# Local attention: masks written by ScalarE, and mixing of unit u−2 ahead of unit u's scores

## The chip, the cores and the metric

One Trainium2 chip, one of its cores. The metric is the device time of one execution in microseconds, the median of the runs. Lower is better.

## What is computed

The reference takes x (4 batches x 512 positions x 128), normalises it, and forms x + s · silu(f). Here s is a causal relu attention with 8 heads, and f is a mixture of local attention and routed attention. Only the local attention is touched by the change:

```python
qkv = xn @ w_qkv.T                      # 16 heads of 64
q = q * cos + rotate_half(q) * sin      # and k alike
bk = look_around(win(k))                # windows of 64: the one before, and the own
allow = (kpos >= 0) & (kpos <= qpos) & (qpos - kpos <= W)
sim = einsum('bhnqd,bhnkd->bhnqk', bq, bk) * DIM_HEAD ** (-0.5)
sim = where(allow, sim, NEG)
attn = softmax(sim); out = einsum('bhnqk,bhnkd->bhnqd', attn, bv)
out = out @ w_lo.T
```

A routed part follows it: for each of 7 windows and 2 groups tokens are chosen, gathered, and attended to.

## The kernel before

Every engine has a program of its own, written out by hand, and semaphores join them. There is no scheduler: each engine does its instructions in the order in which they stand. Three stages follow each other: the causal attention with the routing beside it (to about 250 us), the local attention (about 250 to 487 us), the routed attention (to the end).

The local attention runs over 32 units, `NU`: 4 batches times 8 pairs of heads. A unit covers 512 positions, two heads in the two halves of the partitions. For unit u:

- TensorE, `b_project(s)` (L894): step s gives queries (s even) or keys (s odd) of two units, into PSUM banks 0 and 1.
- VectorE, `b_rope(s)` (L1745): two products with cos and sin, into `rc` and `rs`. GpSimd, `add(s)` (L641): joins them in `rot` with two additions. SyncE, `place` (L535): 16 transfers for each pair of units bring `rot` into `qkT`, in four groups of four.
- TensorE, `b_scores(u)`: four matmuls of an identity with the mask (L976) write 0 or −1e30 into banks 4 and 5, then 32 matmuls (16 with the second head) add the scores (L992, `start=False`).
- VectorE, `b_max(u)` (L1778): row maxima. ScalarE, `b_exp(u, h)` (L1388): exponentials with row sums, into `pB`. VectorE, `b_norm(u, h)` (L1784, L1786): scales them by the reciprocal of the sum.
- TensorE, `b_turn_probs(u)` (L1004): transposes them into banks 2 and 3. ScalarE, `b_probs(u)` (L1395): copies them to `pTB`.
- TensorE, `b_values(u)` (L966): values of the pair into bank 2. ScalarE, `b_valued(u)` (L1406): copies them to `vB`. GpSimd, `shifted(u)` (L648, a drain L649, L650, a drain L651): copies them, moved by one window, to `vS`.
- TensorE, `b_mix(u)` (L1018): probabilities times values, into bank 6, when `vS_in` says that the shift is done. ScalarE, `b_mixed(u)` (L1402): copies to `axB`. TensorE, `b_out(u)` (L1031): the output projection, summed over the 8 pairs in bank 7; after each batch ScalarE's `b_local` (L1414) takes it out.

Two buffers each hold `pB`, `vB`, `vS`, `axB`, `rot` and `qkT`, taken in turn. TensorE's loop over u does scores u, turn u−1, out u−2, mixing u−1, values u+1, projection u+4. VectorE's does maximum u, scaling u, rope u+4, and is the same in both kernels:

```python
for u in range(NU):
    b_max(u)
    b_norm(u, 0)
    b_norm(u, 1)
    ...
    if u + 4 < NU:
        b_rope(u + 4)
```

GpSimd's turn u is shift u+1, add u+4, and then, for u below 4, eight comparisons that build the picks (`pick_columns`, L660), and for u from 4 to 23 one gather (`gather`, L667, an indirect DMA that GpSimd itself writes out). In the last two iterations TensorE does `pick_queries` (L1043). Behind the loop TensorE turns the last unit and begins the routed stage.

Of the kernel before, what the change touches and what calls it, by code (L numbers as in the profile page):

```python
# [21 lines left out]
DH = 64  # L22
H = 16
PAIRS = H // 2
W = 64
# [88 lines left out]
def build(nc, dram, out):  # L114
    ctx = ExitStack()
    with ctx:
# [245 lines left out]
        max_in = sem("max_in")  # L362
        exp_in = sem("exp_in")
        norm_in = sem("norm_in")
        pT_out = sem("pT_out")
        pT_in = sem("pT_in")
        ax_out = sem("ax_out")
# [209 lines left out]
        def _(pool):  # L577
# [108 lines left out]
            pool.wait_ge(s_rows, 16)  # L686
            pool.wait_ge(w_in, W_W2C + 8)
            for u in range(NU):
                if u + 1 < NU:
                    shifted(u + 1)  # L690
                if u + 4 < NU:
                    add(u + 4)
                if u < B:
                    pick_columns(u)
                if u == B:
                    pool.wait_ge(xs0_in, 1)
                    pool.dma_start(k0rows, XS0.rearrange("p j b c -> p (j b c)")).then_inc(keys0_saved, 16)
                    pool.wait_ge(chosen_in, 1)
                if B <= u < B + B * KV_SETS:
                    gather(0, (u - B) // KV_SETS, 1 + (u - B) % KV_SETS)  # L700
# [48 lines left out]
        def _(pe):  # L749
# [208 lines left out]
            def b_values(u):  # L958

                b, p = divmod(u, PAIRS)  # L960
                if u == 0:
                    pe.wait_ge(sT_in, UNITS - 1)
                if u >= 2:
                    pe.wait_ge(pT_in, 2 * (u - 1))
                for k in range(BLK):
                    t = pe.matmul(ps[:, 2, k * P:(k + 1) * P], xlnT[:, b, k * P:(k + 1) * P],  # L966
                                  wv[:, p, :], start=True, stop=True)
                t.then_inc(vB_out, 1)

            def b_scores(u):  # L970

                if u > 0:
                    pe.wait_ge(exp_in, 2 * u)
                for h, odd in ((0, 0), (1, 1), (0, 1), (1, 0)):
                    rows = slice(DH * h, DH * (h + 1))
                    pe.matmul(ps[W * odd:W * (odd + 1), 4 + h, :], identb[rows, rows],  # L976
                              (windowb if odd == h else windowx)[rows, :], start=True, stop=True)
                j, a = divmod(u, 2)
                for qk in range(2):
                    pe.wait_ge(qk_placed[qk][a], PLACED * (j + 1))  # L980
                qT, flat = qkT[:, j % 2, 0, a, :], qkT[:, j % 2, 1, a, :]
                kT = flat.rearrange("p (r i t) -> p r i t", r=2, t=W)
                for i in range(BLK):
                    for h, odd in ((0, 0), (1, 1), (0, 1), (1, 0)):
                        rows = slice(DH * h, DH * (h + 1))
                        w = 2 * i + odd
                        if odd or i == 0:
                            keys = kT[rows, :, i, :]
                        else:
                            keys = flat[rows, W * i:W * (i + 4)].rearrange("p (c t) -> p c t", t=W)[:, 0:4:3, :]  # L990
                        to = ps[W * odd:W * (odd + 1), 4 + h, i * P:(i + 1) * P]
                        t = pe.matmul(to.rearrange("p (c t) -> p c t", t=W), qT[rows, W * w:W * (w + 1)], keys,  # L992
                                      start=False, stop=True, skip_group_check=True)
                        if i == BLK - 1:
                            t.then_inc(sim_out[h], 1)

            def b_turn_probs(u):
                pe.wait_ge(vB_in, min(u + 2, NU))
                if u > 0:
                    pe.wait_ge(pT_in, 2 * u)  # L1000
                for h in range(2):
# [64 lines left out]
            pe.wait_ge(s_bf, 1)  # L1066
            pe.wait_ge(s_late, 16 * N_LATE)
            for u in range(NU):
                b_scores(u)
                if u > 0:  # L1070
                    b_turn_probs(u - 1)
                if u > 1:
                    b_out(u - 2)
                if u > 0:
                    b_mix(u - 1)
                if u + 1 < NU:
                    b_values(u + 1)
                if u + 4 < NU:
                    b_project(u + 4)
                elif u + 2 >= NU:  # L1080
                    at = 2 * (u + 2 - NU)
                    pick_queries(at)
                    pick_queries(at + 1)
            end = NU - 1


            pe.wait_ge(exp_in, 2 * NU)
# [192 lines left out]
        def _(act):  # L1280
# [101 lines left out]
            def b_exp(u, h):  # L1382
# [6 lines left out]
                                       bias=nmB[:, u % 2, at:at + 1], accum_out=rsB[:, u % 2, at:at + 1])  # L1389
                t.then_inc(exp_in, 1)  # L1390

            def b_probs(u):
                for h in range(2):
                    act.wait_ge(pT_out, 2 * u + h + 1)
# [24 lines left out]
            for j in range(W2C_IN_A, 8):  # L1419
                weights(W_W2C + j, 6 + j % 2)  # L1420
            for u in range(NU):
                if u > 0:
                    b_probs(u - 1)
                b_exp(u, 0)
                b_exp(u, 1)
                if u > 0:
                    b_mixed(u - 1)
                if u + 1 < NU:
                    b_valued(u + 1)
                if u > 1 and u % PAIRS == 1:  # L1430
                    b_local(u // PAIRS - 1)
            end = NU - 1
# [61 lines left out]
            def last_exps(b):  # L1494
                act.wait_ge(res_in, b - 1)
                for hf in range(2):
                    half2 = slice(2 * hf, 2 * hf + 2)
                    act.wait_ge(y_ready, b + 1 + hf)
                    act.activation(eN[:, b % 2, half2], yN[:, b % 2, half2], ACT.Tanh).then_inc(e_ready, 1)

            b_probs(end)
            expanded(0, 0)
            null_logits(2)
# [496 lines left out]
```

## Time and profile before

| | us |
|---|---|
| median of 3 runs | 720.5 |
| the runs | 718.66, 720.5, 722.19 |
| span of the profiled execution | 723.5 |
| TensorE busy (share of the span) | 682.9 (94%) |
| VectorE busy | 484.8 (67%) |
| ScalarE busy | 406.2 (56%) |
| GpSimd busy | 258.2 (36%) |
| TensorE's granted clock, mean | 0.990 |

No time of the profiled execution other than its span is given; it is 3.0 us over the median. PE is TensorE, PEld its weight loads, DVE VectorE, ACT ScalarE, POOL GpSimd, SP SyncE; a q behind a name means its sequencer. "L1786" is line 1786 of the kernel. A row of a timeline gives start and duration in us, and in brackets how long the engine was idle before and what ended that; "xN" merges N instructions, each of which is counted to its own end, so that rows of TensorE overlap a little. "issue" is a wait for nothing that the profile shows.

### The profile page before, as it was taken

The page shows a single profiled execution, that of the slowest core. Times are in us where ns is not written, and L with a number is a line of the kernel's source. Part 1 is how long each engine was busy: PE and PEld are TensorE (multiplying, and loading weights), DVE is VectorE, ACT ScalarE, POOL GpSimd, SP SyncE. Part 2 cuts the span into 40 slices and gives each one's busy share as a digit, 9 for nine tenths or more (in the row PEclk, how much of TensorE's full clock was granted, in tenths as well). Part 3 has the DMA queues.
Part 4 walks back from the last instruction along what each step waited for, and adds up shares of the span by engine and source line. Part 5 has one row for each costly group of instructions (what it writes and reads, how often), then busy time and mean ns, then how long its engine had stood idle before and what let it go on. Part 6 is the DMA issues. An engine that isn't in the chain of part 4 may idle for free.

```text
span 723.5 us, 16674 instructions
## 1 busy us (share of the span) xinstructions
PE 682.9 (94%) x5792; PEld 546.4 (76%) x5792; DVE 484.8 (67%) x1041; ACT 406.2 (56%) x1488; POOL 258.2 (36%) x382
## 2 busy tenths in 40 slices
PE   4899999999999989999999999999899999999895
PEld 3677888887887666777777877788688788788674
DVE  6533333338888578877777777667778778877663
ACT  3354444442222466577667767767666766756751
POOL 2130000000000479767676767313545344333110
PEclk9999999999999999999999999999899999999999
DMA  8802000000000232233333333312656455545432
GB/s 252 323 1 65 1 0 0 0 0 0 0 0 1 59 90 60 78 90 78 95 83 86 83 84 86 86 38 74 194 175 197 154 171 168 159 143 166 132 108 67
DMA packets 66617, 65.97 MB, mean 91 GB/s; under 512 B 12368, under 2 KB 52400, under 8 KB 65904
## 3 DMA queue, kind: packets, MB, share of 16 engines
q1 hardware_dynamic: 60320, 45.90, 23.1%
q0 software_dynamic: 6224, 19.14, 7.5%
q8 instruction: 40, 0.66, 0.4%
q14 instruction: 33, 0.27, 0.1%
HBM read 29.50 MB, written 18.61 MB: 66 GB/s over the span
## 4 chain that ended last, share of the span: by engine, by line
PE 59%; POOL 10%; issue 9%; POOLq 8%; DVE 6%; ACT 4%; SPq 1%; DMA 1%; DVEq 1%; ACTq 0%
PE ps L833 10%; PE ps L845 9%; PE ps L1160 7%; PE ps L1094 6%; POOLq L649 6%; PE ps L1144 6%; PE ps L1135 6%; PE ps L820 4%; PE ps L814 4%; POOL early L641 3%; POOL stage L667 3%; ACT stage L1388 2%; POOLq L651 2%; POOL stage L648 2%; POOL early L660 2%
## 5 line engine op out<-in xcount | busy, mean ns | idle before, releaser
L1456 ACT ACTIVATE early<-ps,nmC 128x128 f32<-128x128 f32 (+1 forms) x224 | 77.7, 360 | 57.0 <-DVE nmC L1853 55.0
L641 POOL TENSOR_TENSOR early<-stage 128x512 f32<-128x512 f32 x64 | 86.5, 1373 | 54.9 <-DVE stage L1745 39.8
L1388 ACT ACTIVATE stage<-ps,nmB 128x128 f32<-128x128 f32 x256 | 90.2, 381 | 19.7 <-DVE nmB L1778 18.7
L845 PE MATMUL ps<-stage 128*128 128x128 f32 (+2 forms) x448 | 86.1, 321 | 1.2 <-DVE stage L1639 1.2
L833 PE MATMUL ps<-stage,early 128*128 128x128 f32 (+2 forms) x448 | 87.0, 323 | 0.0
L833 PEld LDWEIGHTS ps<-stage,early 128*128 128x128 f32 x448 | 65.9, 193 | 24.5 <-issue 15.5
L845 PEld LDWEIGHTS ps<-stage 128*128 128x128 f32 x448 | 65.5, 191 | 12.1 <-issue 1.9
L1634 DVE COPY stage<-ps 128x512 f32<-128x512 f32 x32 | 22.1, 692 | 70.5 <-PE ps L820 70.1
L1333 ACT ACTIVATE stage<-ps 128x512 f32<-128x512 f32 x64 | 31.4, 491 | 65.2 <-PE ps L833 65.2
L1395 ACT ACTIVATE stage<-ps 128x512 f32<-128x512 f32 x64 | 35.3, 595 | 49.7 <-PE ps L1004 49.7
L603 POOL COPY gscr<-early 128x128 f32 (+1 forms) x8 | 2.4, 295 | 169.3 <-PE ps L814 169.2
L894 PE MATMUL ps<-early 128*128 128x512 f32 x128 | 60.7, 597 | 0.3 <-DVE stage L1745 0.2
L1786 DVE TENSOR_TENSOR stage<-stage,riB 128x512 f32<-128x512 f32 x64 | 55.1, 861 | 4.8
L1094 PEld LDWEIGHTS ps<-early,G 128*128 128x128 f32 x256 | 47.3, 192 | 14.0 <-issue 5.3
L1094 PE MATMUL ps<-early,G 128*128 128x224 f32 x256 | 55.9, 362 | 1.4 <-ACT stage L1438 1.4
L1388 ACT ACTIVATION_READ_ACCUMULATOR stage<-ps,nmB 128x1 f32 x256 | 56.5, 221 | 0.0
L1850 DVE TENSOR_REDUCE nmC<-ps 128x4 f32<-128x512 f32 (+1 forms) x56 | 35.9, 640 | 28.0 <-PE ps L1135 28.0
L1160 PE MATMUL ps<-early,W2C 128*128 128x224 f32 x256 | 51.5, 355 | 1.6 <-DVE pnT L1888 0.9
L1160 PEld LDWEIGHTS ps<-early,W2C 128*128 128x128 f32 x256 | 47.3, 190 | 3.6 <-ACT early L1468 3.6
L1456 ACT ACTIVATION_READ_ACCUMULATOR early<-ps,nmC 128x1 f32 x224 | 46.0, 205 | 0.0
L1745 DVE TENSOR_TENSOR stage<-ps,cos 128x1024 f32<-128x1024 f32 x32 | 39.0, 1218 | 9.8 <-PE ps L894 8.6
L1328 ACT ACTIVATE stage<-ps 128x512 f32<-128x512 f32 x32 | 19.1, 597 | 46.6 <-PE ps L814 46.6
(217 smaller groups left out, 1492.2 us busy)
## 6 DMA issues: line engine op xcount, KB each, us to landing
early<-early SPq DMA_DIRECT2D x256, 64.0 KB, 2.0
early<-prows SPq DMA_DIRECT2D x128, 64.0 KB, 2.1
prows<-stage POOLq DMA_DIRECT2D x24, 256.0 KB, 2.6
prows<-early POOLq DMA_DIRECT2D x24, 256.0 KB, 2.6
cos<-prows SPq DMA_DIRECT2D x64, 64.0 KB, 2.3
krows<-stage POOLq DMA_DIRECT2D x8, 320.0 KB, 2.7
stage<-krows SPq DMA_DIRECT2D x32, 80.0 KB, 2.4
x<-in_x SPq DMA_DIRECT2D x4, 256.0 KB, 3.8
```

Source lines behind the costliest of these rows:

```text
L641: pool.tensor_tensor(to, a, b, (ALU.subtract, ALU.add)[f]).then_inc(rot_in, 1)
L649: pool.drain()
L833: t = pe.matmul(ps[:, 4 + s, at:at + q1 - q0], xnT[:, b, m * P:(m + 1) * P], yT[:, b % 2, q0:q1], start=True, stop=True)
L845: t = pe.matmul(ps[:, b, q0:q1], vN[:, b % 2, m, :], simA[:, b % 2, s, at:at + q1 - q0], start=False, stop=False, skip_group_check=True)
L894: t = pe.matmul(bank(f), wqk[:, qk, f, p // 2, :], xlnT[:, b, :], start=True, stop=True)
L1094: t = pe.matmul(ps[:, s % 2, i * WQ * NQ:(i + 1) * WQ * NQ], G2[:, g * H + 2 * s + i, :], qsel[:, g, b, NQ:], start=True, stop=True)
L1135: t = pe.matmul(ps[:, 5 + n % 3, hg * P:hg * P + m].rearrange("p (h c) -> p h c", c=Q), U[it % 2][:, w, 4 * hg:4 * hg + 4, :].rearrange("p ...
L1144: pe.matmul(ps[:, 2 + n % 2, :], keys_of(it, w), mixing_of(n), start=True, stop=True).then_inc(cax_out, 1)
L1160: pe.matmul(ps[:, 4, 0:WQ * NQ], W2C[:, g * H + 4 * (i % 4) + i // 4, :], axC[:, i].rearrange("p w q -> p (w q)"), start=(i == 0), stop=False)
L1388: t = act.activation(pB[:, u % 2, at, :], ps[:, 4 + h, i * P:(i + 1) * P], ACT.Exp, bias=nmB[:, u % 2, at:at + 1], accum_out=rsB[:, u % 2, ...
L1456: act.activation(pC[:, n % 2, hg, 0:m], ps[:, 5 + k, hg * P:hg * P + m], ACT.Exp, bias=nmC[:, k, hg:hg + 1], accum_out=rsC[:, k, hg:hg + 1])
L1786: dve.tensor_tensor(pB[:, u % 2, at], pB[:, u % 2, at], riB[:, at].unsqueeze(2).broadcast_to([P, BLK, P]), ALU.mult).then_inc(norm_in, 1)
```

## The change

ScalarE writes the masks of the next unit into banks 4 and 5, by a copy of the f32 mask from SBUF, after unit u's exponentials; TensorE does so for unit 0 alone. A new semaphore `mask_in` releases the scores. TensorE's order in iteration u becomes mixing u−2, scores u, turn u−1, out u−2, projection u+4, values u. ScalarE's becomes mixed u−2, probabilities u−1, exponentials u, masks, valued u. GpSimd's shift moves from unit u+1 to unit u in turn u.

```diff
--- before.py
+++ after.py
@@ -362,6 +362,7 @@
         max_in = sem("max_in")
         exp_in = sem("exp_in")
         norm_in = sem("norm_in")
+        mask_in = sem("mask_in")
         pT_out = sem("pT_out")
         pT_in = sem("pT_in")
         ax_out = sem("ax_out")
@@ -686,8 +687,8 @@
             pool.wait_ge(s_rows, 16)
             pool.wait_ge(w_in, W_W2C + 8)
             for u in range(NU):
-                if u + 1 < NU:
-                    shifted(u + 1)
+                if u > 0:
+                    shifted(u)
                 if u + 4 < NU:
                     add(u + 4)
                 if u < B:
@@ -960,8 +961,8 @@
                 b, p = divmod(u, PAIRS)
                 if u == 0:
                     pe.wait_ge(sT_in, UNITS - 1)
-                if u >= 2:
-                    pe.wait_ge(pT_in, 2 * (u - 1))
+                if u > 0:
+                    pe.wait_ge(pT_in, 2 * u - 1)
                 for k in range(BLK):
                     t = pe.matmul(ps[:, 2, k * P:(k + 1) * P], xlnT[:, b, k * P:(k + 1) * P],
                                   wv[:, p, :], start=True, stop=True)
@@ -970,11 +971,12 @@
             def b_scores(u):
 
                 if u > 0:
-                    pe.wait_ge(exp_in, 2 * u)
-                for h, odd in ((0, 0), (1, 1), (0, 1), (1, 0)):
-                    rows = slice(DH * h, DH * (h + 1))
-                    pe.matmul(ps[W * odd:W * (odd + 1), 4 + h, :], identb[rows, rows],
-                              (windowb if odd == h else windowx)[rows, :], start=True, stop=True)
+                    pe.wait_ge(mask_in, 2 * u)
+                else:
+                    for h, odd in ((0, 0), (1, 1), (0, 1), (1, 0)):
+                        rows = slice(DH * h, DH * (h + 1))
+                        pe.matmul(ps[W * odd:W * (odd + 1), 4 + h, :], identb[rows, rows],
+                                  (windowb if odd == h else windowx)[rows, :], start=True, stop=True)
                 j, a = divmod(u, 2)
                 for qk in range(2):
                     pe.wait_ge(qk_placed[qk][a], PLACED * (j + 1))
@@ -995,7 +997,7 @@
                             t.then_inc(sim_out[h], 1)
 
             def b_turn_probs(u):
-                pe.wait_ge(vB_in, min(u + 2, NU))
+                pe.wait_ge(vB_in, u + 1)
                 if u > 0:
                     pe.wait_ge(pT_in, 2 * u)
                 for h in range(2):
@@ -1066,22 +1068,23 @@
             pe.wait_ge(s_bf, 1)
             pe.wait_ge(s_late, 16 * N_LATE)
             for u in range(NU):
+                if u > 1:
+                    b_mix(u - 2)
                 b_scores(u)
                 if u > 0:
                     b_turn_probs(u - 1)
                 if u > 1:
                     b_out(u - 2)
-                if u > 0:
-                    b_mix(u - 1)
-                if u + 1 < NU:
-                    b_values(u + 1)
                 if u + 4 < NU:
                     b_project(u + 4)
-                elif u + 2 >= NU:
+                if u > 0:
+                    b_values(u)
+                if u + 2 >= NU:
                     at = 2 * (u + 2 - NU)
                     pick_queries(at)
                     pick_queries(at + 1)
             end = NU - 1
+            b_mix(end - 1)
 
 
             pe.wait_ge(exp_in, 2 * NU)
@@ -1389,6 +1392,11 @@
                                        bias=nmB[:, u % 2, at:at + 1], accum_out=rsB[:, u % 2, at:at + 1])
                 t.then_inc(exp_in, 1)
 
+            def b_masks(u):
+                for h in range(2):
+                    act.wait_ge(exp_in, 2 * u + h + 1)
+                    act.activation(ps[:, 4 + h, :], windowf[:], ACT.Copy).then_inc(mask_in, 1)
+
             def b_probs(u):
                 for h in range(2):
                     act.wait_ge(pT_out, 2 * u + h + 1)
@@ -1419,14 +1427,16 @@
             for j in range(W2C_IN_A, 8):
                 weights(W_W2C + j, 6 + j % 2)
             for u in range(NU):
+                if u > 1:
+                    b_mixed(u - 2)
                 if u > 0:
                     b_probs(u - 1)
                 b_exp(u, 0)
                 b_exp(u, 1)
+                if u + 1 < NU:
+                    b_masks(u)
                 if u > 0:
-                    b_mixed(u - 1)
-                if u + 1 < NU:
-                    b_valued(u + 1)
+                    b_valued(u)
                 if u > 1 and u % PAIRS == 1:
                     b_local(u // PAIRS - 1)
             end = NU - 1
@@ -1498,6 +1508,7 @@
                     act.wait_ge(y_ready, b + 1 + hf)
                     act.activation(eN[:, b % 2, half2], yN[:, b % 2, half2], ACT.Tanh).then_inc(e_ready, 1)
 
+            b_mixed(end - 1)
             b_probs(end)
             expanded(0, 0)
             null_logits(2)
```

TensorE in the middle of the loop, where a projection of queries or keys has its turn (L976 the masks, L992 scores, L1004 turn, L1031 out, L1018 mixing, L966 values, L894 projection). Before, one iteration:

```order
L976 MATMUL ps<-windowb,identb 64x512 [waits exp_in]
L976 MATMUL ps<-windowb,identb 64x512
L976 MATMUL ps<-windowx,identb 64x512 x2
L992 MATMUL ps<-early 64x128 [waits k_placed_a,q_placed_a]
L992 MATMUL ps<-early 64x128 x15
L1004 MATMUL ps<-ident,stage 128x128 [waits norm_in,pT_in,vB_in]
...
L1031 MATMUL ps<-early,stage 128x128 [waits ax_in]
L1031 MATMUL ps<-early,stage 128x128 x3
L1018 MATMUL ps<-stage 64x64 [waits ax_in,vS_in,pT_in]
L1018 MATMUL ps<-stage 64x64 x15
L966 MATMUL ps<-early 128x128 [waits pT_in]
L966 MATMUL ps<-early 128x128 x3
L894 MATMUL ps<-early 128x512 [waits roped]
```

With the change (L1020 mixing, L994 scores, L1006 turn, L1033 out, L895 projection, L967 values):

```order
L1020 MATMUL ps<-stage 64x64 [waits ax_in,vS_in,pT_in]
L1020 MATMUL ps<-stage 64x64 x15
L994 MATMUL ps<-early 64x128 [waits k_placed_b,q_placed_b,mask_in]
L994 MATMUL ps<-early 64x128 x15
L1006 MATMUL ps<-ident,stage 128x128 [waits norm_in,pT_in,vB_in]
...
L1033 MATMUL ps<-early,stage 128x128 [waits ax_in]
L1033 MATMUL ps<-early,stage 128x128 x3
L895 MATMUL ps<-early 128x512 [waits roped]
L895 MATMUL ps<-early 128x512
L967 MATMUL ps<-early 128x128 [waits pT_in]
L967 MATMUL ps<-early 128x128 x3
```

The masks are gone, the mixing with its wait for `vS_in` stands ahead of the scores, and projection and values have changed places.

ScalarE at the same place. Before (L1395 probabilities, L1388 exponentials, L1402 mixed, L1406 valued):

```order
L1395 ACTIVATE stage<-ps 128x512 [waits pT_out] x2
L1388 ACTIVATE stage,rsB<-ps,nmB 128x128 [waits pT_out,max_in]
L1388 ACTIVATE stage,rsB<-ps,nmB 128x128 x3
L1388 ACTIVATE stage,rsB<-ps,nmB 128x128 [waits max_in]
L1388 ACTIVATE stage,rsB<-ps,nmB 128x128 x3
L1402 ACTIVATE stage<-ps 128x512 [waits out_done,ax_out]
L1406 ACTIVATE stage<-ps 128x512 [waits vB_out]
```

With the change (L1410 mixed, L1403 probabilities, L1391 exponentials, L1398 masks, L1414 valued):

```order
L1410 ACTIVATE stage<-ps 128x512 [waits out_done,ax_out]
L1403 ACTIVATE stage<-ps 128x512 [waits pT_out] x2
L1391 ACTIVATE stage,rsB<-ps,nmB 128x128 [waits pT_out,max_in]
L1391 ACTIVATE stage,rsB<-ps,nmB 128x128 x3
L1391 ACTIVATE stage,rsB<-ps,nmB 128x128 [waits max_in]
L1391 ACTIVATE stage,rsB<-ps,nmB 128x128 x3
L1398 ACTIVATE ps<-windowf 128x512 [waits exp_in] x2
L1414 ACTIVATE stage<-ps 128x512 [waits vB_out]
```

Two copies into PSUM come in behind the exponentials, and the copy of the mixing now stands at the iteration's start.

## Rows read from the trace of the kernel before

**Rows 1.** The page: span of the profiled execution.

```profile
span 723.5 us, 16674 instructions
```

**Rows 2.** The chain of work that ended last, 261 to 440 us, by line.

```profile
by line: issue 27.9%; POOLq L649 23.6%; POOL early L641 12.6%; POOL stage L667 10.0%; POOLq L651 7.9%; POOL stage L648 7.8%; POOL early L660 7.2%; DMA early<-early 1.1%; SPq L535 0.9%; POOLq L635 0.8%; PE ps L992 0.2%
```

**Rows 3.** Who waited for whom, GpSimd, 261 to 436 us.

```profile
POOL stage L650 <- issue: 34.8, 19, 3.1
...
POOL early L641 <- DVE stage L1745: 1.3, 1, 1.3
```

**Rows 4.** Timeline of TensorE over unit 13's iteration; columns start, duration, instruction, [idle].

```profile
346.37 0.40 PE L976 MATMUL ps<-windowb,identb 64*64 64x512 bf16 x2
...
346.61 1.04 PE L992 MATMUL ps<-early 64*64 64x128 f32 x32
...
349.50 1.15 PE L1018 MATMUL ps<-stage 128*64 128x64 f32 x32
...
350.58 1.16 PE L966 MATMUL ps<-early 128*128 128x128 f32 x8
...
351.58 1.88 PE L894 MATMUL ps<-early 128*128 128x512 f32 x4
...
353.39 0.40 PE L976 MATMUL ps<-windowb,identb 64*64 64x512 bf16 x2
```

**Rows 5.** Timeline of GpSimd: one turn, and one with a long drain.

```profile
343.63 0.62 POOL L648 COPY stage<-stage 64x512 f32<-64x512 f32 x1
...
350.66 0.62 POOL L648 COPY stage<-stage 64x512 f32<-64x512 f32 x1
352.66 1.06 POOL L650 COPY stage<-stage 64x384 f32<-64x384 f32 x1 [1.38 <-issue]
...
432.29 0.50 POOL L650 COPY stage<-stage 64x384 f32<-64x384 f32 x1 [2.61 <-issue]
```

**Rows 6.** Timeline of VectorE and ScalarE in the same iteration.

```profile
346.48 1.23 DVE L1745 TENSOR_TENSOR stage<-ps,cos 128x1024 f32<-128x1024 f32 x1
...
348.75 1.28 DVE L1778 TENSOR_REDUCE nmB<-ps 128x4 f32<-128x512 f32 x2
349.47 0.37 ACT L1388 ACTIVATE stage<-ps,nmB 128x128 f32<-128x128 f32 x1
...
352.66 0.69 DVE L1786 TENSOR_TENSOR stage<-stage,riB 128x512 f32<-128x512 f32 x1
...
353.50 1.23 DVE L1745 TENSOR_TENSOR stage<-ps,cos 128x1024 f32<-128x1024 f32 x1
```

**Rows 7.** Timeline around unit 26's scores.

```profile
436.76 0.62 POOL L648 COPY stage<-stage 64x512 f32<-64x512 f32 x1
...
438.77 0.62 POOL L650 COPY stage<-stage 64x384 f32<-64x384 f32 x1 [1.40 <-issue]
...
439.62 1.10 PE L992 MATMUL ps<-early 64*64 64x128 f32 x32 [0.15 <-DMA early<-early]
```

**Rows 8.** Timeline from unit 29's masks to unit 30's.

```profile
459.64 0.63 ACT L1402 ACTIVATE stage<-ps 128x512 f32<-128x512 f32 x1
...
459.84 0.40 PE L976 MATMUL ps<-windowb,identb 64*64 64x512 bf16 x2 [0.98 <-ACT stage L1388]
...
460.12 0.65 ACT L1406 ACTIVATE stage<-ps 128x512 f32<-128x512 f32 x1
...
462.72 0.37 ACT L1388 ACTIVATE stage<-ps,nmB 128x128 f32<-128x128 f32 x1
...
465.46 0.66 ACT L1402 ACTIVATE stage<-ps 128x512 f32<-128x512 f32 x1
...
465.68 0.40 PE L976 MATMUL ps<-windowb,identb 64*64 64x512 bf16 x2 [0.47 <-ACT stage L1388]
```

**Rows 9.** Timeline: unit 31's scores.

```profile
473.01 1.04 PE L992 MATMUL ps<-early 64*64 64x128 f32 x32
```

**Rows 10.** Timeline: VectorE while GpSimd adds, at 294 us.

```profile
293.86 1.80 DVE L1786 TENSOR_TENSOR stage<-stage,riB 128x512 f32<-128x512 f32 x1
```

## Prediction

> **What bounds the kernel now.** I read the page first, for the span [rows 1]. The local attention runs 32 units from about 251 to 487 us, and there the page shows three engines well filled, so shares don't decide. The chain of waits does: over 261 to 440 us nearly all of it is GpSimd, its adds (L641), gathers (L667), copies (L648, L650) and drains (L649, L651), and TensorE has 0.2% [rows 2]. The table of who waited for whom says the same from the other side: in 175 us GpSimd waited 1.3 us for another engine, once; the 34.8 us before L650 are its own drain behind a gather [rows 3]. It works through shift, add and gather without a pause, unit after unit, and the others live from what it delivers.
>
> Second, one unit on each engine. TensorE's iteration lasts 7.02 us without a wait: 346.37 to 353.39 [rows 4]. Its masks take 0.24 us (346.37 to 346.61), since the four matmuls run side by side; the mixing takes 1.08, the values 1.00, the projection 1.81. GpSimd's turn was 7.03 us (343.63 to 350.66), just as long [rows 5]. Over the 13 turns from 343.63 to 436.76 the mean is 93.13/13 = 7.16 us [rows 5, 7]. VectorE and ScalarE make a loop: rope at 346.48, maximum at 348.75, exponentials at 349.47, last scaling at 352.66, rope again at 353.50 [rows 6]. Only about 0.08 of the 0.15 us before the second rope is idle that could go, so this loop needs 6.95 us, masks or no masks. So TensorE at 7.02, the loop at 6.95 and GpSimd at 7.16 are three bounds within 3% of each other, and GpSimd's is the last.
>
> Third, where GpSimd meets TensorE. The scores of an even unit 2j need keys of add 2j+1, four transfers later. Unit 26 is the last that waits: its scores start at 439.62, released by the transfer [rows 7]. Behind it GpSimd has no gather and runs ahead.
>
> **The masks.** 31 times four matmuls go: 31 × 0.24 = 7.4 us of TensorE. Up to unit 26 this is off the path, which is GpSimd's; TensorE then idles 0.24 us more. I count 0 there. If GpSimd were not the bound, the period could fall only to the loop's 6.95.
>
> ScalarE gets 62 copies of 128x512 from SBUF into PSUM. No row shows that direction. The nearest are its 512-wide copies out of PSUM, 0.48 us from start to start (459.64 to 460.12) and 0.63 to 0.66 long [rows 8]. Two masks in a row then cost 0.96 to 1.32 us; I take 1.05, since they follow each other as those rows do, plus a semaphore. Below 0.96 would need a faster copy than any 512-wide one here. ScalarE has the room, with 56% busy over the span. But the masks stand between unit u's exponentials and unit u+1's scores.
> The Trainium skill (ScalarE: Activation LUTs, Step-by-step: what each stage is for) says that a ScalarE write to PSUM is quicker than one to SBUF; by it the two masks would stay at or under 0.96 us and the sum below would be 0.1 us smaller.
>
> **The order.** TensorE's iteration u now is mixing u−2, scores u, turn u−1, out u−2, projection u+4, values u. Projection and values no longer stand between one unit's exponentials and the next scores. But the mixing does stand ahead of the scores, and it waits for GpSimd's shift u−2 (vS_in). Before, the shift of unit u was wanted by mixing u in iteration u+1, behind the scores and the turn. GpSimd's turns hold the same work at the same times: add 4 starts when VectorE's rope 4 ends, on both sides, and each turn has one shift, now of unit u instead of u+1. So the shift in turn 24 (436.76 to 439.39 [rows 7]) now is unit 24's, and mixing 24 stands ahead of scores 26: 439.39 + 0.08 for the semaphore + 1.08 for the mixing = 440.55, where the scores started at 439.62. That is **+0.93 us**, by which all units from about 8 to 26 come later relative to GpSimd; it adds once, as GpSimd does not wait for TensorE in return (values 14 leave TensorE at 351.58 [rows 4], and GpSimd takes them up a turn after 350.66, at about 357.7 [rows 5]; the later place of the values takes some 1.3 us of that).
>
> **From unit 26 to the end** GpSimd has let go. Units 26 to 28 have ropes, and the loop of VectorE and ScalarE sets them at 6.95 on both sides: from the last exponential on, masks (1.05) and scores (1.04) take less than the last scaling (0.69) and the rope (2.27, from 346.48 to 348.75) [rows 6] by 0.9 us. **0 us.** Units 28 on have no rope. Then the path is scores, turn, copies of the probabilities, exponentials, next scores: 459.84 to 465.68, 5.84 us, exponentials from 462.72 to 465.46 [rows 8]. In it 0.24 of mask matmuls give way to 1.05 of mask copies: 6.65, **+0.8 us**, for unit 29 to 30 (28 to 29 was still set by a rope). Unit 30 to 31 is full with TensorE's own work, picks of queries among it: from about 465.92 to 473.01 [rows 8, 9], 0.24 less, **−0.2 us**. After scores 31 the change still has values 31 to do, which before were done an iteration sooner: **+1.0 us** [rows 4]. The last mixing also comes an iteration later, but it is the same work in the same stretch. What follows starts with TensorE, so a delay stays.
>
> Sum: 0.93 + 0 + 0.8 − 0.2 + 1.0 = +2.5 us. The profiled execution's span 723.5 [rows 1] would become 726.0. The median of the runs is 720.5, 3.0 below that span and inside 718.66 to 722.19; on it I get **723.0 us**, +0.35%. Half a per cent, 3.6 us, is about what this measurement can tell from no change, so this forecast is "the same".
>
> **Rivals.**
> *Slower, by contention of GpSimd with VectorE* (25%). VectorE's scaling L1786 and GpSimd's reads get in each other's way: the copy L650 that starts with it at 352.66 takes 1.06 us, and 0.50 elsewhere [rows 5, 6]; while GpSimd adds, the scaling takes 1.80 instead of 0.69 [rows 10, 6]. Who meets whom depends on when the scaling falls in GpSimd's turn, and the change ties that: scores follow the shift by 1.16 us, the scaling follows the scores. Of the 17 turns 8 to 24, 13 have a short copy in the timeline. If a bit over half of them pay 0.56, that is +4.3 on top: 727.3. It decides from a mean turn of about 7.2 us on. For it: VectorE's moment is now fixed to GpSimd's. Against: by my times the first scaling would fall into the drain, as in the cheap turns.
> The Trainium skill (SBUF — State Buffer, Who interferes with whom) has it as a lock: a VectorE instruction with two SBUF inputs and a GpSimd one that reads SBUF exclude each other, and the one that came second waits. The trace agrees: 1.06 − 0.50 and 1.80 − 0.69 are waits of the second comer [rows 5, 10].
>
> *Faster, because TensorE is the bound after all* (12%). Its iterations of 7.02 without a wait speak for it [rows 4]. Then 31 × 0.24 = 7.4 go, 713.1 us. Against it: the chain [rows 2], the transfer that releases scores 26 [rows 7], and the loop at 6.95, which allows only 0.07 per unit.
>
> *Faster, by a luckier meeting with VectorE* (5%): no turn with a copy over 0.6 and no long drain (2.61 instead of 1.38 [rows 5]). Five long drains at 1.2 less: −6, with the rest +2.5: 717.
>
> *The masks on ScalarE cost more than thought, or TensorE still waits as long as before* (3%): with 1.3 us each the path from exponentials to scores grows by 1.55, the period passes 7.16 by up to 0.3, and some 31 units pay that: 732.
>
> **How the numbers follow.** The forecast, GpSimd as bound with +2.5, has 55%; its own range, with the masks at 0.96 to 1.32 and GpSimd's mean turn 0.1 us up or down over 17 turns, is 721 to 725.5. The rivals have 25, 12, 5 and 3. The range 716.5 to 728 takes in the forecast, the lucky case and most of the contention, and leaves out the 713 and the 732. Faster by over 0.5% (under 716.9): the 12 and most of the 5, with 0.17 in all. Slower by over 0.5% (over 724.1): most of the 25, the 3, and the top of the forecast's own range, less what of the contention stays small: 0.29. The same: 0.54.
>
> **What would show it.** In the profile of the change: no mask matmuls after unit 0, and two copies per unit at about 0.5 us pitch. The chain over 261 to 440 still on GpSimd, and its mean turn between 7.0 and 7.2. Scores ended in their wait by the mixing, and that by GpSimd's copy L651 (shift), with scores 26 near 440.6. TensorE idle some 0.3 us per unit where it had none. Units 29 to 30 at 6.65. The local stage ends some 2.5 us later. It is wrong if scores follow each other at 6.8 to 6.95 with GpSimd waiting for ScalarE's values; then GpSimd was never the bound. It is wrong to the other side if turns of 7.2 and more show copies over 0.6 and adds over 1.5 us.

## The result, and the profile after

The change runs in 724.62 us (median of 20 runs, 722.05 to 726.35), the kernel before in 722.00 beside it (20 runs, 718.32 to 724.64). The ratio is 1.0032, 95% interval 1.0017 to 1.0047: slower by 0.3%, inside the half per cent that I had called no change, 1.6 us above the 723.0 foretold. A second series gave 1.0010, 0.9978 to 1.0042, which can't be told from no change. The profiled execution took 723.54 us.

The page of the change, against [rows 1]:

```profile
span 721.7 us, 16482 instructions
```

The span is 1.8 us shorter than the one before, while the median is longer. Single executions of the kernel before range over 6 us, and the part behind the local stage, which is the same program in both, took between 234.3 and 238.3 us in the four profiles used here. So I take the local stage from marks inside it, and use two profiles of each kernel: L(u) is the start of unit u's score matmuls (L992 before, L994 now), and the stage runs from L(0) to the start of the last mixing.

| us | before | before, 2nd | change | change, 2nd | difference of the means |
|---|---|---|---|---|---|
| L(0) to L(8) | 59.58 | 59.44 | 58.44 | 58.43 | −1.1 |
| L(8) to L(26) | 128.17 | 127.46 | 128.39 | 128.11 | +0.4 |
| L(26) to L(28) | 14.10 | 14.10 | 13.85 | 13.85 | −0.25 |
| L(28) to L(29) | 6.35 | 6.48 | 6.78 | 6.77 | +0.4 |
| L(29) to L(30) | 5.85 | 5.84 | 6.67 | 6.67 | +0.8 |
| L(30) to L(31) | 7.09 | 7.09 | 6.71 | 6.71 | −0.4 |
| L(31) to last mixing | 12.61 | 12.61 | 13.17 | 13.17 | +0.6 |
| the stage | 233.74 | 233.03 | 234.02 | 233.72 | +0.5 |

The forecast had +2.5 us in this stage; it is +0.5. The marks also show the pace: undisturbed units follow each other by 7.02 us before, and by 7.07 in the change. That is the number to explain, because TensorE's list has become 0.24 us shorter.

The chain of waits of the change over 320 to 440 us, its shares by line and one turn of it (start, duration, what), against [rows 2]:

```profile
by line: ACT stage L1391 41.3%; DVE stage L1756 33.2%; issue 13.5%; DVE nmB L1789 8.6%; DVE riB L1795 2.5%; DVE stage L1797 0.9%; DVEq L1796 0.4%
...
360.99 2.34 DVE stage L1756 x2
363.33 0.61 DVE nmB L1789
...
363.97 2.92 ACT stage L1391 x16
...
366.91 0.18 DVE riB L1795
...
368.07 2.34 DVE stage L1756 x2
```

GpSimd has left the chain; over the whole of 261 to 440 us not one of its 248 pieces is GpSimd's. What stands there is the loop of VectorE and ScalarE: rope, maximum, eight exponentials, last scaling, rope. TensorE isn't in these 120 us either. Its timeline in the same iteration, against [rows 4]:

```profile
360.87 1.10 PE L994 MATMUL ps<-early 64*64 64x128 f32 x32 [0.36 <-ACT ps L1398]
...
362.83 1.06 PE L1033 MATMUL ps<-early,stage 128*128 128x128 f32 x8
363.72 1.88 PE L895 MATMUL ps<-early 128*128 128x512 f32 x4
365.44 1.05 PE L967 MATMUL ps<-early 128*128 128x128 f32 x8
366.43 1.15 PE L1020 MATMUL ps<-stage 128*64 128x64 f32 x32
367.94 0.78 PE L994 MATMUL ps<-early 64*64 64x128 f32 x20 [0.36 <-ACT ps L1398]
```

No mask matmul is left. The scores wait 0.36 us for the masks of ScalarE, not for the mixing: the mixing starts at 366.43 and the scores at 367.94, later than the mixing alone would allow. VectorE, ScalarE and GpSimd in that iteration, against [rows 5, 6]:

```profile
365.76 0.69 DVE L1797 TENSOR_TENSOR stage<-stage,riB 128x512 f32<-128x512 f32 x1
366.91 0.18 DVE L1795 RECIPROCAL riB<-rsB 128x4 f32<-128x4 f32 x1 [0.45 <-ACT stage L1391]
367.16 0.98 DVE L1797 TENSOR_TENSOR stage<-stage,riB 128x512 f32<-128x512 f32 x1
368.07 1.21 DVE L1756 TENSOR_TENSOR stage<-ps,cos 128x1024 f32<-128x1024 f32 x1
```

```profile
366.73 1.16 ACT L1398 ACTIVATE ps<-windowf 128x512 f32<-128x512 f32 x2
367.77 0.63 ACT L1414 ACTIVATE stage<-ps 128x512 f32<-128x512 f32 x1
```

```profile
362.37 0.99 POOL L668 DMA_INDIRECT stage<-xrows,chosen  x1 [0.15 <-issue]
363.36 0.62 POOL L649 COPY stage<-stage 64x512 f32<-64x512 f32 x1
365.34 0.51 POOL L651 COPY stage<-stage 64x384 f32<-64x384 f32 x1 [1.36 <-issue]
366.16 3.12 POOL L642 TENSOR_TENSOR early<-stage 128x512 f32<-128x512 f32 x2 [0.31 <-issue]
```

The last scaling (367.16) starts inside GpSimd's adds (from 366.16) and takes 0.98 us; the first one (365.76), which starts 0.09 us before GpSimd's copy ends and ahead of the adds, takes 0.69. The 0.29 us stand on the loop. By "the lock" I mean below this loss, which each of the two engines has from the other. The Trainium skill (SBUF — State Buffer, Who interferes with whom) describes this as an exclusive lock that the second comer waits for; the trace agrees, with 0.98 against 0.69. It works the other way too: the two adds take 3.12 together, and 2.49 where they meet nothing (nogather_after, below).

The two masks take 1.04 us, 366.73 to 367.77. One copy of them is 643 ns long, over 62 of them:

```profile
L1398 ACT ACTIVATE ps<-windowf 128x512 f32<-128x512 f32 x62 | 36.0, 643 | 0.0
...
L1410 ACT ACTIVATE stage<-ps 128x512 f32<-128x512 f32 x32 | 20.5, 642 | 2.2 <-PE ps L1020 2.1
L1414 ACT ACTIVATE stage<-ps 128x512 f32<-128x512 f32 x31 | 19.8, 639 | 0.0
```

### The profile page after: what moved, and what is told of

It reads as the page before. It is cut to its first block, busy times and chain, and to the rows that moved or that the text cites. A ratio compares the mean times of both kernels' runs of the same rounds, so it can differ in the third digit from the quotient of the medians.

```text
span 721.7 us, 16482 instructions
## 1 busy us (share of the span) xinstructions
PE 671.1 (93%) x5662; PEld 544.0 (75%) x5668; DVE 482.8 (67%) x1041; ACT 437.8 (61%) x1550; POOL 264.1 (37%) x382
## 4 chain that ended last, share of the span: by engine, by line
PE 60%; DVE 15%; ACT 14%; issue 5%; DMA 2%; SPq 1%; DVEq 1%; POOL 1%; ACTq 0%; POOLq 0%
ACT stage L1391 11%; PE ps L846 9%; PE ps L834 9%; DVE stage L1756 7%; PE ps L1163 7%; PE ps L1097 6%; PE ps L1138 6%; PE ps L1147 6%; PE ps L821 4%; PE ps L815 4%; PE ps L895 2%; DVE nmB L1789 2%; PE ps L994 1%; PE ps L1006 1%; DMA RS<-RU 1%
## 5 line engine op out<-in xcount | busy, mean ns | idle before, releaser
L642 POOL TENSOR_TENSOR early<-stage 128x512 f32<-128x512 f32 x64 | 94.5, 1496 | 57.1 <-DVE stage L1756 42.0
L1391 ACT ACTIVATE stage<-ps,nmB 128x128 f32<-128x128 f32 x256 | 90.2, 382 | 12.4 <-DVE nmB L1789 11.9
L895 PE MATMUL ps<-early 128*128 128x512 f32 x128 | 62.3, 610 | 1.9 <-DVE stage L1756 1.5
L1391 ACT ACTIVATION_READ_ACCUMULATOR stage<-ps,nmB 128x1 f32 x256 | 56.6, 221 | 0.0
L1403 ACT ACTIVATE stage<-ps 128x512 f32<-128x512 f32 x64 | 35.1, 604 | 23.9 <-PE ps L1006 23.9
L994 PE MATMUL ps<-early 64*64 64x128 f32 x1024 | 35.3, 275 | 14.0 <-ACT ps L1398 13.5
```

Source lines behind the costliest of these rows:

```text
L642: pool.tensor_tensor(to, a, b, (ALU.subtract, ALU.add)[f]).then_inc(rot_in, 1)
L895: t = pe.matmul(bank(f), wqk[:, qk, f, p // 2, :], xlnT[:, b, :], start=True, stop=True)
L1391: t = act.activation(pB[:, u % 2, at, :], ps[:, 4 + h, i * P:(i + 1) * P], ACT.Exp, bias=nmB[:, u % 2, at:at + 1], accum_out=rsB[:, u % 2, ...
```

## The experiments

The theory after this reading: VectorE and ScalarE's loop is the bound of the change, 6.78 us without GpSimd and 7.07 with the lock, so TensorE's 0.24 us have nowhere to go. The rival is the prediction's: GpSimd is the bound, and the others show only its rhythm.

**before_again, after_again.** Both kernels unchanged, 12 executions each, for the scatter.

> The kernel before against itself. Every theory: ratio 1.000, interval within 0.2% of it. Its profile is a second one of before: TensorE's iterations at 7.02 us without a wait in the middle of the local attention, scores of unit 26 near 439.6 us if GpSimd's turn is a steady bound; several us away if the meeting of GpSimd and VectorE is chance.

> The change once more. Ratio 1.002 to 1.005 by the first measurement. Its profile is a second one of the change: units at 7.07 us up to unit 26, 6.78 from 26 to 28, then 6.67 (theory A: a loop of VectorE and ScalarE, slowed by GpSimd's lock, sets the pace). Theory B (GpSimd's turn is the bound): units between 7.0 and 7.3, changing from profile to profile, with the mixing ending the wait of the scores.

Measured: 723.20 (12 runs; ratio 1.0002, 0.9968 to 1.0036) and 723.46 (12 runs; 1.0010, 0.9978 to 1.0042). Their profiles are the second columns above. Each stretch of the stage came again within 0.8 us; what lies behind the last mixing did not: 237.9 and 238.3 us before, 235.7 and 234.3 in the change. That part holds the same work in both.

**masks_only.** The kernel before, with ScalarE writing the masks and TensorE's order kept.

```diff
-                    pe.wait_ge(exp_in, 2 * u)
+                    pe.wait_ge(mask_in, 2 * u)
...
+            def b_masks(u):
...
+                if u + 1 < NU:
+                    b_masks(u)
```

> Only the masks go to ScalarE, the order of before stays. Theory A (loop of VectorE and ScalarE, 6.78 us, plus the lock with GpSimd): units near 6.9 to 7.1, the ropeless units 28 to 30 at 6.6 instead of 5.84, in all 0 to +2 us, ratio 1.000 to 1.003. Theory C (the masks on TensorE were the bound): up to 7.4 us less, ratio 0.990. My prediction's terms give +0.6 us.

**order_only.** The change, with the masks back on TensorE.

```diff
-                    pe.wait_ge(mask_in, 2 * u)
-                else:
...
+                    pe.wait_ge(exp_in, 2 * u)
+                for h, odd in ((0, 0), (1, 1), (0, 1), (1, 0)):
...
-                if u + 1 < NU:
-                    b_masks(u)
```

> Only the order changes, TensorE keeps its masks. Theory A: TensorE is full at 7.02 us again, units at 7.02 to 7.1, and the last values behind scores 31 cost 1.0 us: 0 to +1.5 us, ratio 1.000 to 1.002. Theory B (GpSimd's shift holds up the mixing and with it the scores): +0.93 +1.0, ratio 1.003. If the order is what gains, ratio under 0.998.

Measured: 723.84 (12 runs; 1.0013, 0.9989 to 1.0038) and 721.80 (12 runs; 0.9991, 0.9967 to 1.0014). Neither half can be told from no change. Their profiles say more. The pace of undisturbed units is 7.06 in the one and 7.07 in the other, and the last scaling takes 0.97 and 0.98: either half alone brings it into the lock. From unit 8 on single units take up to 7.88, and the local stage lasts 235.5 and 235.4 us in these profiles, where it lasts 233.4 before and 233.9 with the change, on the mean of two. The two halves don't add up to the whole. In masks_only a meeting can be worse than 0.98; VectorE and GpSimd around 402 us:

```profile
402.14 1.78 DVE L1795 TENSOR_TENSOR stage<-stage,riB 128x512 f32<-128x512 f32 x1
403.85 1.21 DVE L1754 TENSOR_TENSOR stage<-ps,cos 128x1024 f32<-128x1024 f32 x1
```

```profile
402.11 2.96 POOL L642 TENSOR_TENSOR early<-stage 128x512 f32<-128x512 f32 x2 [0.31 <-issue]
```

The end comes apart cleanly. From L(28) to L(31), before takes 19.29 us, order_only 19.13 (6.40, 5.84, 6.89), masks_only 20.46 (6.88, 6.67, 6.91), the change 20.16. So the masks on ScalarE cost the ropeless end 1.0 to 1.2 us, and the order alone next to nothing there.

**nogather_after, nogather_before.** SyncE loads fixed rows where GpSimd gathered chosen ones for the first group, in the change and in the kernel before. The routed part then works on rows that nobody chose, so the output is another one; the local part is the same. It takes 20 gathers and their drains from GpSimd, and so asks what the other engines do when those are out of their way.

```diff
+                if 3 <= j < 13:
+                    for n in (2 * (j - 3), 2 * (j - 3) + 1):
+                        gb, gk = divmod(n, KV_SETS)
+                        sp.dma_start(XF[:, B + gb, gk, :], xrows[gb * N:gb * N + P, :]).then_inc(gathered[gb], 16)
...
-                if B <= u < B + B * KV_SETS:
-                    gather(0, (u - B) // KV_SETS, 1 + (u - B) % KV_SETS)
```

> The change, with the 20 gathers of the first group taken from GpSimd; SyncE loads as many rows that nobody chose, so the routed keys are other ones. Theory A: GpSimd then adds right behind the rope, while VectorE takes maxima, the lock goes, units fall from 7.07 to 6.78 from unit 6 or so: 5 us less in the local stage (about 229). Theory B gives a fall too, to TensorE's 6.78. If neither holds, the stage stays at 234.

> The kernel before with the first group's gathers taken from GpSimd (SyncE loads as many rows that nobody chose, so the routed keys are other ones). TensorE is then the bound at 7.02 us a unit by theory A: 126.4 us from unit 8's scores to unit 26's, against 127.5 to 128.2 with gathers, and 122.0 for the change without gathers. So the masks are worth 0.24 us a unit only where GpSimd is out of the way. Theory B: the same 7.02.

Measured, one execution each: 719.27 and 718.68 us. The pace is 6.78 in the change, 18 units (8 to 26) in 122.0 us, and 7.02 in the kernel before, 18 units in 126.4. In nogather_after, VectorE and GpSimd:

```profile
364.76 0.69 DVE L1802 TENSOR_TENSOR stage<-stage,riB 128x512 f32<-128x512 f32 x1
365.37 1.22 DVE L1761 TENSOR_TENSOR stage<-ps,cos 128x1024 f32<-128x1024 f32 x1
```

```profile
361.08 2.49 POOL L649 TENSOR_TENSOR early<-stage 128x512 f32<-128x512 f32 x2 [0.56 <-DVE stage L1761]
366.07 0.60 POOL L656 COPY stage<-stage 64x512 f32<-64x512 f32 x1 [2.50 <-ACT stage L1419]
```

The scaling is back at 0.69, the rope starts 0.61 behind it instead of 0.91, and the two adds take 2.49 instead of 3.12. Here the change earns its 0.24 us per unit, 7.02 against 6.78. With the gathers in, the lock puts 0.29 on the loop and takes all of that back. TensorE was busy for 116.2 of 117 us in nogather_after (316 to 433), so its own list fills the 6.78; that the loop has the same size follows from the change, 7.07 less the 0.29.

The gain stays in the middle. The whole stage takes 229.8 us in nogather_after and 228.7 in nogather_before: the 4.4 us won from unit 8 to 26 are lost again, 2.6 in the first eight units and 2.7 from unit 28 to 31, of which about 1.6 is a stretch at a lower clock (see what stays open).

In undisturbed units of the kernel before, the scaling keeps its 0.69; in four units of the first profile GpSimd's short copy waits instead, as in [rows 5, 6]. From unit 8 on a meeting shows in the pace only in single units of 7.1 to 7.8; units 3 to 7 take 7.6 to 8.2 in both profiles, with scalings of up to 1.80.

**more_after2.** A memset of 0.31 us more in each turn of GpSimd. If GpSimd is the bound, each unit pays it.

```diff
+                if u >= B:
+                    pool.memset(zerob[:, 0:N // 2], 0.0)
```

> The change, and a memset of 128x256 bf16, some 0.3 us, in each GpSimd turn from 4 on; it only writes. Theory A (a loop of VectorE and ScalarE with GpSimd's lock; GpSimd's own work is 6.4 to 6.5 us a turn, the rest is waiting for the lock): units stay within 0.1 us of 7.07, the local stage within 2 us of 234. Theory B (GpSimd's turn is the bound): each turn up to 26 takes about 0.3 us more, 5 us or more in the stage.

Measured, one execution: 719.18 us. GpSimd in one turn:

```profile
358.40 0.30 POOL L695 MEMSET zerob<- 128x256 bf16 x1
...
360.95 0.60 POOL L649 COPY stage<-stage 64x512 f32<-64x512 f32 x1 [1.08 <-ACT stage L1416]
...
362.75 2.50 POOL L642 TENSOR_TENSOR early<-stage 128x512 f32<-128x512 f32 x2 [0.46 <-DVE stage L1758]
365.18 0.31 POOL L695 MEMSET zerob<- 128x256 bf16 x1
```

With more work the turn is shorter, 6.78 us from memset to memset, and GpSimd waits 1.08 in it for ScalarE's values. In this execution GpSimd isn't the bound. Its adds (362.75 to 365.2) run beside the maximum and the exponentials, are over before the last scaling, and take 2.50.

**more_tail.** The same memset, on top of the mask matmuls for the end (tail_after, below), 12 executions. I wanted to know whether the memset makes the fast rhythm or only happened on it.

```diff
+                if u >= B:
+                    pool.memset(zerob[:, 0:N // 2], 0.0)
...
-                if u > 0:
+                if 0 < u < NU - 3:
```

> The change with the memset of 0.3 us in each GpSimd turn from 4 on and TensorE's masks for units 29 to 31. Theory A: units at 6.78 us again, with GpSimd waiting about 1 us a turn for the values; ropeless units at 5.84; the stage 231.0 - 1.4 = about 229.6 us, the time 4 to 5 us under before, ratio 0.992 to 0.995. If the fall of more_after2 was chance of one execution, its units are at 7.07 here and the ratio is 0.999 to 1.001.

Measured: 722.26 (12 runs; 1.0005, 0.9987 to 1.0023). My expectation of 6.78 fell: the pace in its profile is mostly 7.06 and 7.07, with some units up to 7.35. GpSimd and VectorE:

```profile
364.50 0.51 POOL L651 COPY stage<-stage 64x384 f32<-64x384 f32 x1 [1.04 <-issue]
365.31 3.19 POOL L642 TENSOR_TENSOR early<-stage 128x512 f32<-128x512 f32 x2 [0.31 <-issue]
```

```profile
366.37 0.98 DVE L1801 TENSOR_TENSOR stage<-stage,riB 128x512 f32<-128x512 f32 x1
```

In this turn the drain gave the 0.31 us back (1.04 instead of 1.36), and the adds still meet the scaling. If GpSimd's turn were the bound, 0.31 us more in each of the turns 4 to 26 would be 7 us; the stage takes 233.4, only 1.2 over that of tail_after (232.2), which has no memset. GpSimd's turn is therefore not the bound of the change. There are two rhythms with the same code in this loop, one of 7.07 with the lock and one of 6.78 without. The memset doesn't choose between them, and what does is open.

**split_after, split_before.** If the loop is the bound, a piece of the rope can be put into its 0.45 us of idle before the last reciprocal. The cosine half of the rope goes between the two scalings, in the change and in the kernel before.

```diff
+                if u + 4 < NU:
+                    b_rope(u + 4, (0,))
...
-                    b_rope(u + 4)
+                    b_rope(u + 4, (1,))
```

> The change, with VectorE's rope in two halves: the product with cos between the two scalings of a unit, the one with sin behind them. Theory A (a loop of VectorE and ScalarE of 6.78 us, 7.07 with GpSimd's lock, is the bound of the change): the first half fills VectorE's idle time of 0.45 us, the loop gets 0.5 to 0.7 us shorter, units come down to TensorE's 6.78 or nearly, 3 to 5 us off the local stage. Theory B (GpSimd's turn is the bound): units stay at 7.0 to 7.2, no gain.

> The kernel before with the same two halves. Theory A: in the middle of the stage TensorE is full at 7.02 us, so little gain there, at most 0.1 us a unit; some gain in units 3 to 8, where the loop waits. 1 to 3 us less. Theory B: none.

Measured: split_after 718.79 (12 runs; 0.9958, 0.9933 to 0.9983, so 0.4% faster than the kernel before), its stage 228.7 us in the profile, 5.1 under the change's 233.9. VectorE in it:

```profile
362.07 0.69 DVE L1800 TENSOR_TENSOR stage<-stage,riB 128x512 f32<-128x512 f32 x1
362.68 1.22 DVE L1758 TENSOR_TENSOR stage<-ps,cos 128x1024 f32<-128x1024 f32 x1
363.82 0.17 DVE L1798 RECIPROCAL riB<-rsB 128x4 f32<-128x4 f32 x1
364.06 1.35 DVE L1800 TENSOR_TENSOR stage<-stage,riB 128x512 f32<-128x512 f32 x1
365.33 1.21 DVE L1758 TENSOR_TENSOR stage<-ps,sin 128x1024 f32<-128x1024 f32 x1
```

The reciprocal has no wait any more. The lock is still met, now at 1.35, and the pace is 6.7 to 7.1, 18 units in 124.9 us. A shorter loop alone makes the stage shorter, so the loop was the bound.

split_before took 736.23 (6 runs; 1.0173, 1.0147 to 1.0200), a stage of 246.7, 13.3 over the mean before; I had expected a small gain. VectorE and TensorE:

```profile
365.21 1.23 DVE L1747 TENSOR_TENSOR stage<-ps,cos 128x1024 f32<-128x1024 f32 x1 [1.22 <-PE ps L894]
366.35 0.17 DVE L1787 RECIPROCAL riB<-rsB 128x4 f32<-128x4 f32 x1
366.59 0.69 DVE L1789 TENSOR_TENSOR stage<-stage,riB 128x512 f32<-128x512 f32 x1
```

```profile
359.73 0.66 PE L1004 MATMUL ps<-ident,stage 128*128 128x128 f32 x4 [0.69 <-DVE stage L1789]
...
363.29 1.88 PE L894 MATMUL ps<-early 128*128 128x512 f32 x4
365.10 0.40 PE L976 MATMUL ps<-windowb,identb 64*64 64x512 bf16 x2
...
367.34 0.66 PE L1004 MATMUL ps<-ident,stage 128*128 128x128 f32 x4 [0.37 <-DVE stage L1789]
```

In the old order the projection is the last thing in TensorE's iteration. The early half of the rope has to wait for it (1.22), the second scaling stands behind that rope, and TensorE's turn waits for the scaling (0.69, 0.37). In the new order the projection is done earlier (363.72 in the change's rows above, with values and mixing behind it). So the order brings nothing by itself, but it takes this wait away, which makes room for the split. No run has the split with the new order and the masks on TensorE, so what the masks add to that room is not shown.

**tail_after, split_tail.** Mask matmuls on TensorE again for units 29 to 31, where no rope covers ScalarE's copies; alone, and with the split.

```diff
-                if u > 0:
+                if 0 < u < NU - 3:
...
-                if u + 1 < NU:
+                if u + 1 < NU - 3:
                     b_masks(u)
```

> The change, but TensorE writes the masks of units 29 to 31 as before. If ScalarE's masks are what the ropeless units pay for, units 28 to 29 fall from 6.78 to about 6.35, 29 to 30 from 6.67 to 5.84, and 30 to 31 rise by up to 0.3: 1.0 us less in the stage (about 233). If not, nothing changes.

> The rope in two halves and TensorE's masks for units 29 to 31: the two gains should add, 228.7 - 1.0 = 227.7 us for the stage, ratio about 0.993 to 0.996 against the kernel before.

Measured: tail_after 719.70 us in one execution. L(28) to L(31) is 6.01, 5.84, 6.89, that is 18.74 instead of 20.16, and the stage 232.2. split_tail 717.88 (9 runs, 714.38 to 721.51; 0.9912, 0.9878 to 0.9946): the lowest median of all and 0.9% faster than the kernel before, though its interval overlaps that of split_after, so that the masks at the end add to the split is not shown. In the profile the gain at the end is there, but the stage takes 231.8 us, not the 227.7 expected: from unit 8 to 26 it needs 127.6 where split_after needed 124.9, and in most of these units the first scaling now meets the adds and takes 1.0 to 1.8. That execution was the slowest of the nine, so the others may have met less. TensorE in it, at unit 29 and 30:

```profile
457.75 0.40 PE L980 MATMUL ps<-windowb,identb 64*64 64x512 bf16 x2 [0.67 <-ACT stage L1393]
...
463.59 0.40 PE L980 MATMUL ps<-windowb,identb 64*64 64x512 bf16 x2 [0.67 <-ACT stage L1393]
```

The 5.84 us between the two are the same as before the change, where the change has 6.67.

## Why the prediction came out as it did

The time was forecast at 723.0 and came at 724.62, on the right side and in the range. The medians differ by 2.6 us where the sum had 2.5; that closeness is luck, as the local stage, where all of the sum lay, differs by 0.5. The mechanism up to unit 26 was wrong, and errors of both signs cancelled.

*GpSimd's turn as the last bound: wrong.* A chain that ran through GpSimd without a wait and a mean turn of 7.16 [rows 2, 3, 5, 7] were taken for its need. But GpSimd stretches: its adds take 2.5 us alone and 3.1 against VectorE, the drain behind a gather 1.0 to 3.1. An engine that doesn't wait isn't at its limit if its instructions grow with what is around them. nogather_before keeps 7.02 without the gathers, more_after2 runs at 6.78 and more_tail at 7.06 with 0.31 us of work more. TensorE's 7.02 set the pace before in most units from 8 on, as the rival of 713 us had said.

*Masks off TensorE worth nothing up to unit 26: right in size, for another reason.* The gain isn't lost behind GpSimd's turn. It is taken back by the loop of VectorE and ScalarE with the lock on it, 7.07 against TensorE's 7.02. That is also why the rival of 713 us failed: the bound it named was the right one, and the next one came 0.05 us above it.

*The loop at 6.95: mis-sized, it is 6.78.* I took the last scaling's duration, 0.69 of the 0.84 us up to the rope [rows 6], as work. Start to start the two need 0.61, so 0.23 of it was idle, not 0.08: 7.02 − 0.23 = 6.79. The change gives the same, 7.07 less the 0.29 of the lock, and its unit 27 takes 6.78.

*Mixing ahead of the scores, +0.93: didn't happen.* The scores wait for the masks, and GpSimd's copy for the mixing is done before TensorE comes to it (365.85 and 366.43 in the rows above). Scores 26 start at 438.80 and 437.89, not near 440.6. L(26) − L(0) fell, by 0.6 on the mean, of which −1.1 lies in the first eight units. I have not followed that part further.

*Units 26 to 28, 0: it was −0.25.* The same error of the loop's size: the first of the two periods is 7.07 where it was 7.08, the second, behind the last meeting with GpSimd's adds, 6.78 where it was 7.02.

*Unit 29 to 30, +0.8: right*, +0.83. But unit 28 to 29, said to be set by a rope, paid as well: +0.36. With mask matmuls it is 6.01 (tail_after), with copies 6.78.

*Unit 30 to 31, −0.2: −0.4.* *Values behind scores 31, +1.0: mis-sized, +0.56.* In the kernel before, TensorE's last turn (478.87) took 1.38 us, where such a turn takes 1.09 elsewhere, so part of the values went into a wait that had been there.

*The masks' price, 1.05 for two: right*, 1.04. The Trainium skill (ScalarE: Activation LUTs, Step-by-step: what each stage is for) has a write to PSUM as the quicker one. It isn't seen here, with 643 ns into PSUM and 639 and 642 into SBUF; but these copies differ in their source too, so no run tests it by itself.

*The rival of contention (25%):* the lock is real and steady, but on VectorE's side of the loop (0.29 per unit), not in GpSimd's copy L651, which stays at 0.51 from the seventh copy on. Its 4.3 us on top did not come, as 0.24 per unit had just been freed on TensorE.

What stays open: the local stage accounts for +0.5 us of the two profiles each, the medians say +2.6 in the first series and +1.25 in the second, whose interval takes in 0. The rest isn't located. In the profiles the routed stage is 2 to 4 us shorter in the change, which is against the medians and within the scatter of single executions.

Part of the rest may be TensorE's clock. In the 35 executions of the kernel before that ran beside after_again, the time rises by about 0.6 us for each 0.001 that the mean granted clock falls; the mean is 0.9943 there and 0.9927 in after_again, by an estimate 0.9 us. The profiles show a place where the change could lose it. TensorE's scores of unit 1 in the change, and of unit 29 in nogather_after:

```profile
258.85 1.10 PE L994 MATMUL ps<-early 64*64 64x128 f32 x32 [2.56 <-ACT ps L1398]
```

```profile
453.69 1.88 PE L999 MATMUL ps<-early 64*64 64x128 f32 x32 [1.78 <-ACT ps L1403]
```

In the one the granted clock is 0.50 (1.2 GHz) from 260.4 to 263.8 and that unit takes 7.46 us, where after_again without the stretch takes 6.78; in the other it is 0.51 from 453.9 to 457.3 and the unit takes 8.23, where the change takes 6.67. TensorE had stood idle for the masks just before, 2.56 us at the first place where the kernel before had waited 1.55. Six of the eight profiles with both the masks and the new order have such a stretch in the local stage, none of the six others. That the mask copies bring it on is not shown: after_again had the same wait of 2.56 us, and no stretch in the stage.

No run tells what sets the rhythm of 6.78 or of 7.07.

## What to carry to other kernels

When bounds lie as close as 7.02 and, with the lock, 7.07, taking 0.24 us from one buys only the distance to the next, so measure each alone (take one engine's work out, as the nogather runs do) before shortening any. Build a loop's need from starts to starts, never from durations, and don't take an engine for the bound because it never waits: add a little work to it and see whether anyone pays. An order that is worth nothing can be what makes the next step possible: against the kernel before, the split of the rope cost 1.7% in the old order and gave 0.4% on top of the change, or 0.9% with mask matmuls at the end.

## What the runs showed of the hardware

- A scaling of VectorE with two SBUF operands and GpSimd's adds stretch each other: 0.69 us becomes 0.98, 1.35 or 1.78, and the 2.5 us of two adds become 3.1. The two engines then keep step, and the same meeting comes in each unit.
- The same instructions settle into either of two rhythms, 6.78 or 7.07 us per unit. Both were seen with 0.31 us of extra work on GpSimd.
- The drain behind a gather varies: mostly 1.1 to 1.6 us in the change and 1.0 to 1.5 with the memset, up to 3.1 in the kernel before. What stretches it is not shown.
- A copy of 128x512 by ScalarE takes 643 ns from SBUF into PSUM and 639 to 642 from PSUM into SBUF.
- TensorE's granted clock fell to 0.5 (1.2 GHz) for 3.4 us once or twice in the local stage of six of the 14 profiles, in five of them after an idle time of 1.78 or 2.56 us. It cost 0.7 us in one unit and 1.6 in another.
